# Scan output and second experts as one pipeline over eight groups, with their weights loaded during the scan

## What was changed

`scan_output` and `stage_experts1` become one function, `stage_tail`. The weights of both are loaded by the SyncE queue at the start of the scan, into tiles that outlive it; to make room, the weights of the first layer are freed before the scan. Moments and norm coefficients are taken group by group. While the experts of group n run, the projection of group n + 2 is done between the steps of the experts, and the routing of group n + 1 as before. GpSimd makes the normalised and gated tile `v` of every group but the first. ScalarE takes over three copies out of PSUM that VectorE did, and a Sqrt in each group. The third routing weight rides in an empty block of `parts`, so four transposes of each group are dropped. TensorE is three experts behind in place of two, with four `scaled` buffers in place of three, and all loops of this part are unrolled. The diff, cut to its core:

```diff
+        tail_weights(nc, g, sb)          # in stage_scan1: tiles that outlive the scan
         scan_inputs(nc, g, uz, dt, xd, a)
         scan_states(nc, g, uz, dt, xd, a)
-        scan_output(nc, g, uz, dt)
+        stage_tail(nc, g, uz, dt)
...
+        @block.sync                      # in scan_states
+        def _(sp):
+            load_tail_weights(g, sp)
...
+LAG = 3
+        # GpSimd
+            def finish(m):
+                done = (m - 1) * V_STEPS
+                pool.wait_ge(coef, chain_base(m - 2) + chain_steps(m - 2))
+                if m >= 2:
+                    pool.wait_ge(vT_psum, 2 * (m - 2) + 2)
+                for k in range(GT):
+                    nc.gpsimd.tensor_scalar(v[m % 2][:, k, :], y[:, m * GT + k, :], rs[:, m, GT + k:GT + k + 1],
+                                            sh[:, m, GT + k:GT + k + 1], ALU.mult, ALU.add).then_inc(v_step, 1)
+                pool.wait_ge(v_step, done + GT)
+                nc.gpsimd.tensor_tensor(v[m % 2][:, :, :], v[m % 2][:, :, :], every(ln_g), ALU.mult).then_inc(v_step, 1)
...
+                nc.gpsimd.tensor_tensor(v[m % 2][:, :, :], v[m % 2][:, :, :], skip[m % 2][:, :, :], ALU.add).then_inc(v_step, 1)
...
+                nc.gpsimd.tensor_tensor(v[m % 2][:, :, :], v[m % 2][:, :, :], gated(m % 2, m), ALU.mult).then_inc(v_step, 1)
...
+            skips(0)
+            skips(1)
+            finish(1)
+            for m in range(2, NG):
+                skips(m)
+                finish(m)
         # TensorE
             def turn_weights(n):
                 pe.wait_ge(route, n * ROUTE_STEPS + ROUTE_STEPS)
                 for k in range(GT):
-                    tr(m_ps[:, k * P:(k + 1) * P], parts[:, k, :, :], g.ident[:, :])
-                for k in range(GT):
-                    ins = tr(n_ps[0:ME, k * P:(k + 1) * P], weight[:, k, 2, :], g.ident[:, :])
+                    ins = tr(m_ps[:, k * P:(k + 1) * P], parts[:, k, :, :], g.ident[:, :])
...
+            def group(n):
                 for j in range(MC):
-                    spread_weight(n, p, j)
-                    if j >= 2:
-                        expert(n, j - 2)
-                    elif prev:
-                        expert(n - 1, MC - 2 + j)
+                    spread_weight(n, j)
+                    if j >= LAG:
+                        expert(n, j - LAG)
+                    elif n:
+                        expert(n - 1, MC - LAG + j)
+                    if n + 2 < NG:
+                        if j == 2:
+                            turn_v(n + 2, 0)
+                        if j == 4:
+                            turn_v(n + 2, 1)
+                        if j == 6:
+                            project(n + 2)
+                    if j == ME + LAG - 1:
+                        bias(n)
+                        if n:
                             turn_out(n - 1)
...
+            turn_v(0, 0)
+            turn_v(0, 1)
+            project(0)
             turn_x(0)
-            address(0, 0)
+            address(0)
             rank(0)
+            turn_v(1, 0)
+            turn_v(1, 1)
+            project(1)
             turn_weights(0)
-            group(0, 0, False, True)
-            with pe.Fori(0, NG // 2 - 1) as i:
-                group(i * 2 + 1, 1, True, True)
-                group(i * 2 + 2, 0, True, True)
...
+            for n in range(NG):
+                group(n)
         # ScalarE, in each group
+                if n:
+                    copy_y(n - 1)
+                if n + 2 < NG:
+                    copy_vT(n + 2, 0)
+                if n + 1 < NG:
+                    copy_xT(n + 1)
+                if n + 2 < NG:
+                    copy_vT(n + 2, 1)
+                if n + 1 < NG:
                     copy_address(n + 1)
+                if n + 2 < NG:
+                    sqrt(n + 2)
                 act.wait_ge(product, n * MC + ME)
                 nc.scalar.activation(hT[:, :], h_ps[:, :], ACT.Gelu).then_inc(h_sb, 1)
+                if n + 1 < NG:
                     exps(n + 1)
+                    copy_weights(n + 1)
         # VectorE
+            def routing_next(n, j):
+                if j == 0:
+                    norm(n, (0, 1))
+                if j == 1:
+                    norm(n, (2, 3))
+                if j in (9, 10):
+                    lists(n, j - 9)
+                if j in (11, 12):
+                    marks(n, j - 11)
+                if j == 14:
+                    exponents(n)
...
+            def moments_next(c, j):
+                if j in (2, 3) and has_y(c):
+                    y_stats(c + 2, (2 * (j - 2), 2 * (j - 2) + 1))
+                if j == 7:
+                    add_projected(c)
+                    x_stats(c)
+                if j == 8:
+                    chain_a(c)
+                if j == 9:
+                    chain_b(c)
+                if j == 10:
+                    chain_c(c)
+                if j == 13:
+                    chain_d(c)
+                if j == 14:
+                    chain_e(c)
+
+            y_stats(0, range(GT))
+            chain(-2)
+            first_v()
...
+            exponents(0)
+            add_projected(1)
+            x_stats(1)
...
+            for n in range(NG):
                 for j in range(MC):
+                    scale(n, j)
+                    if n + 2 < NG:
+                        moments_next(n + 2, j)
+                    if n + 1 < NG:
+                        routing_next(n + 1, j)
+                    if n and j == 20:
                         add_out(n - 1)
```

More of the change, by code:

```diff
@@ L1972, in _ @@
                         unit(i * 2 + p, p, q)
[L1975 to L2106, removed]
@@ L2111, with tail_weights @@
 MC = 2 * ME
-def stage_experts1(nc, g):
-    with ExitStack() as ctx:
[L2123 to L2129, removed]
+THIRD = 3 * ME
+LAG = 3
+def tail_weights(nc, g, sb):
+    g.tail = Ctx()
+    g.tail.ln_g, g.tail.ln_b, g.tail.d_p = sb("ln_g", [P, DI]), sb("ln_b", [P, DI]), sb("d_p", [P, DI])
+    g.tail.w_o = sb("w_o", [P, DB, D])
+    g.tail.w_a, g.tail.w_z = sb("w_a", [P, MA]), sb("w_z", [MA, NR * ME])
+    g.tail.w, g.tail.b2 = sb("w", [P, MC, P]), sb("b2", [P, D])
+    g.tail.spread = sb("spread", [P, MC, P], BF16)
+    g.tail.loaded, g.tail.b2_zero = nc.alloc_semaphore("tail_loaded"), nc.alloc_semaphore("tail_b2_zero")
@@ new lines, with load_tail_weights @@
+TAIL_LOADS = 10
+def load_tail_weights(g, sp):
+    tw = g.tail
+    for dst, name in ((tw.ln_g, "ln_g"), (tw.ln_b, "ln_b"), (tw.d_p, "D_param")):
+        row = g.dram[f"L1_attn_{name}"].rearrange("(a n) -> a n", a=1)
+        sp.dma_start(dst[:, :], row.to_broadcast([P, DI])).then_inc(tw.loaded, 16)
+    sp.dma_start(tw.w_o[:, :, :], g.dram["L1_attn_W_out_T"].rearrange("(c p) n -> p c n", p=P)).then_inc(tw.loaded, 16)
+    sp.dma_start(tw.w_a[:, :], g.dram["L1_ffn_P_w_T"]).then_inc(tw.loaded, 16)
+    sp.dma_start(tw.w_z[:, :], g.dram["L1_U_T"]).then_inc(tw.loaded, 16)
+    sp.dma_start(tw.spread[:, :, :].rearrange("r e n -> r (e n)"), g.dram["c_spread1"]).then_inc(tw.loaded, 16)
+    sp.dma_start(tw.w[:, 0:ME, :], g.dram["L1_W1_T"]).then_inc(tw.loaded, 16)
+    sp.dma_start(tw.w[:, ME:MC, :], g.dram["L1_W2_T"]).then_inc(tw.loaded, 16)
+    sp.wait_ge(tw.b2_zero, 1)
+    sp.dma_start(tw.b2[THIRD:THIRD + ME, :], g.dram["L1_ffn_b2"]).then_inc(tw.loaded, 16)
+    sp.wait_ge(tw.loaded, 16 * TAIL_LOADS)
@@ new lines, in stage_tail @@
+def stage_tail(nc, g, uz, y):
+    with ExitStack() as ctx:
+        sem = sem_maker(nc, g, "tl")
+        sb, ps = tensor_makers(nc, ctx, "tl")
+        tw = g.tail
+        ln_g, ln_b, d_p, w_o, w_a, w_z, w, b2, spread = (tw.ln_g, tw.ln_b, tw.d_p, tw.w_o, tw.w_a, tw.w_z, tw.w, tw.b2,
+                                                         tw.spread)
+        skip = [sb(f"skip{p}", [P, GT, DI]) for p in range(2)]
+        v = [sb(f"v{p}", [P, GT, DI]) for p in range(2)]
+        vT = sb("vT", [P, 2, BANK])
+        both = sb("both", [P, 2 * GT, 6])
+        lnw = sb("lnw", [P, 4, 2 * GT])
+        rs, sh = sb("rs", [P, NG + 2, 2 * GT]), sb("sh", [P, NG + 2, 2 * GT])
@@ L2141, in stage_experts1 @@
         w3T = [sb(f"w3T{p}", [P, TOK]) for p in range(2)]
-        scaled = [sb(f"scaled{k}", [P, TOK]) for k in range(3)]
+        scaled = [sb(f"scaled{k}", [P, TOK]) for k in range(4)]
         hT, yT = sb("hT", [P, TOK]), sb("yT", [P, TOK])
-        m_ps, n_ps = ps("m_ps", [P, BANK]), ps("n_ps", [P, BANK])
+        t_ps, m_ps = ps("t_ps", [P, BANK]), ps("m_ps", [P, BANK])
         w_ps = [ps(f"w_ps{k}", [P, BANK]) for k in range(3)]
         h_ps, y_ps, o_ps = ps("h_ps", [P, BANK]), ps("y_ps", [P, BANK]), ps("o_ps", [P, BANK])
-        w_in, ln_step, ready = sem("w_in"), sem("ln_step"), sem("ready")
+        pads, moments, coef, root = (sem(n) for n in ("pads", "moments", "coef", "root"))
+        skip_step, v0_step, v_step = sem("skip_step"), sem("v0_step"), sem("v_step")
+        vT_psum, vT_sb, q_psum, mid_sb = (sem(n) for n in ("vT_psum", "vT_sb", "q_psum", "mid_sb"))
```

(284 more changed lines are left out.)

100 lines of the change are left out of this document (36 added, 64 removed).

## The program it belongs to

```python
# after the scan: y, u, silu(z) are (128, 32, 256)
yn = (y - mu) * rsqrt(var + 1e-5) * ln_g + ln_b
y = (yn + D_param * u) * silu(z)
x = x + einsum('ble,de->bld', y, W_out)

# second experts, on layernorm(x) as 4096 rows of 128
xa = xf @ P_w.T
C1, C2, C3 = (route(xa, U, k=3) for U in (U1, U2, U3))   # softmax over the top 3 of 12
h = gelu(sum_e C1[:, e] * (xf @ W1[e].T), approximate=False)
y = sum_e C2[:, e] * (h @ W2[e].T) + C3 @ b2
x = x + y
```

## Baseline

| | us |
|---|---|
| median of 3 executions | 1990.7 |
| lowest and highest | 1988.94 and 1991.46 |
| profiled execution, its own time | 1989.05 |
| span of the profile | 1987.2 |
| busy in the span: TensorE (PE) | 1602.9 |
| busy in the span: VectorE (DVE) | 1403.6 |
| busy in the span: ScalarE (ACT) | 989.3 |
| busy in the span: GpSimd (POOL) | 484.3 |

### One profiled run, no edit

The page is one execution under the profiler, slowest core; times in us unless marked ns, Lnnn a source line. Parts: engine busy times, 40 slices in busy tenths (PEclk is TensorE's granted clock), DMA queues, the critical chain, the costliest instruction groups (busy, mean ns, idle before and its releaser), DMA issues. The chain is left out here.

```text
span 1987.2 us, 37884 instructions
## 1 busy us (share of the span) xinstructions
PE 1602.9 (81%) x11056; PEld 1044.5 (53%) x11056; DVE 1403.6 (71%) x3795; ACT 989.3 (50%) x2687; POOL 484.3 (24%) x503
## 2 busy tenths in 40 slices
PE   6999999999998997888967845776776433698998
PEld 3666666666664554555645744565665433243443
DVE  5777777777775665666864447999999855576775
ACT  3666666666663332333322258999999410111110
POOL 1111111111111010000001107888888551000000
PEclk9999999999999998998988977889888766799999
DMA  4111011110109100001660000000000000000000
GB/s 128 33 32 30 23 32 32 32 32 21 32 12 292 47 0 1 1 0 54 195 202 0 0 0 0 1 0 1 1 0 0 11 0 21 28 6 11 6 6 16
DMA packets 69349, 66.54 MB, mean 33 GB/s; under 512 B 5695, under 2 KB 66834, under 8 KB 69266
## 3 DMA queue, kind: packets, MB, share of 16 engines
q1 hardware_dynamic: 66598, 64.00, 10.7%
q10 hardware_dynamic: 2668, 1.62, 0.3%
HBM read 61.41 MB, written 4.19 MB: 33 GB/s over the span
## 5 line engine op out<-in xcount | busy, mean ns | idle before, releaser
L1962 PE MATMUL ss_y_ps<-ss_h,ss_diag 128*128 128x256 f32 x1024 | 266.1, 424 | 132.1 <-ACT sc_dt L1880 92.0
L1962 PEld LDWEIGHTS ss_y_ps<-ss_h,ss_diag 128*128 128x128 f32 x1024 | 217.2, 215 | 180.7 <-issue 93.9
L595 ACT ACTIVATE x_probs<-x_probs,x_neg_max 128x257 f32<-128x257 f32 x512 | 253.6, 498 | 63.2 <-DVE x_neg_max L696 63.2
L696 DVE CUSTOM_DVE_ANT_0 x_probs<-x_s_ps,x_mask_b 128x257 f32<-128x257 f32 x512 | 187.2, 422 | 132.6 <-PE x_s_ps L403 132.6
L1864 ACT ACTIVATE ss_decay<-sc_dt,sc_a 128x256 f32 (+1 forms) x496 | 207.1, 473 | 1.8 <-DVE ss_h L1927 1.8
L1918 DVE SCALAR_TENSOR_TENSOR ss_decay<-ss_decay,ss_h 128x1024 f32<-128x1024 f32 x124 | 152.3, 1228 | 29.3 <-ACT ss_decay L1864 29.1
L1874 ACT ACTIVATE ss_come<-ss_dtu,sc_xd 128x256 f32<-128x256 f32 x384 | 163.1, 507 | 6.6 <-POOL ss_dtu L1820 6.6
L1834 POOL TENSOR_TENSOR ss_diag<-all_ident,sc_xd 128x512 f32<-128x512 f32 x128 | 160.7, 1256 | 11.4 <-PE ss_y_ps L1962 1.4
L413 PE MATMUL x_pT_ps<-all_ident,x_probs 128*128 128x128 f32 x1024 | 162.0, 281 | 0.6 <-DVE x_pT L703 0.6
L703 DVE COPY x_pT<-x_pT_ps 128x512 f32<-128x512 f32 x256 | 161.2, 668 | 0.0
L1927 DVE CUSTOM_DVE_ANT_0 ss_h<-ss_come,ss_decay 128x1024 f32<-128x1024 f32 x124 | 149.9, 1209 | 0.0
(11 more groups left out here) (363 smaller groups left out, 3110.2 us busy)
## 6 DMA issues: line engine op xcount, KB each, us to landing
x_ctx_t<-ctxT SPq DMA_DIRECT2D x48, 514.0 KB, 3.8
kept_ctx_t<-ctxT SPq DMA_DIRECT2D x16, 514.0 KB, 7.9
kept_ctx_n<-ctx SPq DMA_DIRECT2D x16, 512.0 KB, 8.4
x_ctx_n<-ctx SPq DMA_DIRECT2D x16, 512.0 KB, 4.0
all_x<-x SPq DMA_DIRECT2D x4, 512.0 KB, 7.3
x_mid<-all_x SPq DMA_DIRECT2D x32, 64.0 KB, 3.8
all_x<-x_mid SPq DMA_DIRECT2D x4, 512.0 KB, 7.5
out<-all_x SPq DMA_DIRECT2D x8, 256.0 KB, 2.0
```

The lines of the kernel that those rows point to most:

```text
L595: ins = nc.scalar.activation(probs[p][:, n, :], probs[p][:, n, :], ACT.Exp, scale=-1.0, bias=neg_max[p][:, n:n + 1], accum_out=sums[p][:, ...
L696: vec.tensor_tensor_reduce(probs[p][:, n, :], s_ps[:, c, 0:S2], mask_b[:, :], -1.0, -MASKED, ALU.add, ALU.min, neg_max[p][:, n:n + 1]).the ...
L1962: ins = nc.tensor.matmul(y_ps[p][:, 0:DI], diag[q][:, m, :], h[q][:, m, :], start=(q == 0 and m == 0), stop=(q == NQ - 1 and m == NH - 1))
```

## Expected

The prediction took waits from engine to engine to bound the stretch after the scan, and TensorE to bound the groups. Its terms summed as 1990.7 - 90 + 14 = 1915 us, range 1892 to 1938.

## Timing with the edit

The edit saved 2.4% of the run time.

The changed kernel takes 1941.26 us (median of 4, 1938.04 to 1945.75), against 1989.82 us for the kernel before beside it: a ratio of 0.9758, 95% interval 0.9736 to 0.9781. It is faster by 48.6 us, where 75.7 us were forecast.

A forecast was written before the change was run, and what follows sets the result against it.

The forecast's parts named there:

- The gain: From the scan's end to the experts' first spread weight, only group 0's needs and a wait remain: 139 to 49 us.
- The give-back: In the eight groups of experts, added work on TensorE and VectorE makes them 289 us in all, 14 more.
- the step that failed: In the groups of experts, GpSimd at 2.35 us a pass needs under 20 us and is not the limit.
- The length of a group: Six groups of experts take 37 us each and the last two near 33.5, where each took near 34.4.
- 2.7 us more on TensorE: In six groups, eight transposes and 16 matmul instructions are added and four transposes dropped: about 2.7 us.
- a crowded VectorE order: In six groups VectorE gains moments, an addition and coefficients, loses three copies; its first half takes 19 us, as TensorE's.
- TensorE's longer lag: In the groups, the longer lag hides little, as VectorE's first half is as long as TensorE's, 19 us.
- The way to slower: Crowded VectorE makes each expert step a round trip of spread, scale and product: groups 51 us, kernel 2034 us; slower 0.04.

## Review

### Why the prediction was half right

The forecast was 1915 us, range 1892 to 1938, and 1941.3 us were measured. The way and most of the gain came as forecast; the price paid in the groups of experts did not.

**The gain: the serial output stage went under the experts.** The prediction said that the stretch from the scan's end to the experts' first step waits from engine to engine, and that only the work for the first group, and a wait for the second group's projection, would be left of it: 49 us of 139, a gain of 90. By the trace the stretch took 143.5 us, as the prediction had its start 4 us late, and 56.7 us are left: a gain of 87, and this is the main cause of the measured speed-up. TensorE runs 67 instructions in the stretch where it ran 215; the rest of its work stands between the steps of the experts. That 56.7 lies near 49 is in part luck: 15 us of it are waits on GpSimd, told next, that the prediction did not have, so the work alone is nearer 42 us. The early load of the weights has a share in it: with the loads put back to the start of the merged stage the kernel took 1954.8 us, 13.5 us more.

**The give-back: the step that failed.** The prediction said of GpSimd that, at 2.35 us a pass, it "needs under 20 us in a group and is not the limit". Its time was right (13.9 us busy in a group), and what followed from it was wrong. The groups gave back 40 us, not 14, because small VectorE steps (copies, casts, additions, multiplications) with both ends in SBUF stand still while a GpSimd pass is under way. In four groups the passes started just as VectorE came to the second half of the routing. Then a cast of 96 elements took 2.29 us in place of 0.21, five such steps took 9.9 us together in place of 1.2, TensorE idled for 7.9 us, and its granted clock was 0.60 in the 5.6 us after that. From Gelu to Gelu these groups took 45.2, 44.8, 44.6 and 40.5 us, and the next one, with the same work on TensorE but no GpSimd pass, 33.9 us.

The trace of the kernel before already held the sign. Two of its rows, ahead of the experts (start, length, engine, line, operation), and the mean of the same step in the experts' own norm, with no GpSimd pass beside it:

```profile
1581.44 2.34 POOL L2011 TENSOR_TENSOR so_skip<-so_skip,so_ln_b 128x1024 f32<-128x1024 f32 x1
1581.47 2.37 DVE L97 TENSOR_TENSOR so_lnw<-all_bn 128x32 f32<-128x32 f32 x1
```

```profile
L97 DVE TENSOR_TENSOR e_lnw<-all_bn 128x32 f32<-128x32 f32 x1 | 0.2, 208 | 0.0
```

Behind a GpSimd pass, 32 elements took 2.37 us; without one, 0.21.

Two runs show that this is the cause. With GpSimd's passes narrowed to 8 of 256 columns, and every instruction of the other engines kept, the period from Gelu to Gelu fell to 34.0 us and the kernel to 1887.0 us. With all of GpSimd's work kept, but started at moments at which VectorE has few of these steps, the period was 33.9 to 34.7 us and the kernel took 1898.5 us, 43 us less than the changed kernel. The second run also excludes that GpSimd slows others whenever it runs. Not all of the 43 us lie in the four groups: the way from the first spread weight to the first Gelu, where normalising steps met a pass, shrank from 27.3 to 21.3 us as well.

The section "SBUF: two separate sides" of the page "SBUF — State Buffer" of the Trainium skill states this as a rule: VectorE and GpSimd share a pair of SBUF ports as an exclusive lock, held for a whole instruction. By that rule a VectorE operation in a mode that uses two ports, or with two SBUF inputs where the GpSimd operation reads SBUF as well, waits for a GpSimd operation that started first, and the other way round. The trace agrees: a waiting step ends with the GpSimd pass of about 2.35 us, and the multiplication with an operand in PSUM keeps its 0.69 us beside a pass.

**The length of a group without these waits.** The prediction gave six of the groups 37 us each, for 2.7 us more on TensorE and a crowded VectorE order. TensorE did gain work (33.3 us busy in a group of 33.9, against 31.7 in one of 34.2 before), but it fills waits that groups had before. With GpSimd's passes moved to other moments, the time from the first spread weight to the end was 269.8 us, 5 less than before the change, not 14 more. So the work was put too high, and the waits were left out; in the stretch ahead of the groups likewise, where the waits make up 15 of 56.7 us, and 45.5 us were left once most of them were gone with the narrowed passes. The two errors pull in opposite ways: with the passes narrowed, and nearly all waits gone, the kernel took 1887.0 us, which is below the forecast range. What TensorE's longer lag, the copies moved to ScalarE and the dropped transposes gave, each by itself, is not shown.

**The way to slower**, in which every expert step becomes a round trip of three engines and groups take 51 us, did not come about: VectorE's multiplications by the routing weight kept 0.68 us, and TensorE's waits for them in a group of 45.2 us come to 1.8 us, against 8.0 us for the end of the routing.

### What to carry to other kernels

Work that is moved to GpSimd is not free because GpSimd has time: list VectorE's short SBUF-to-SBUF copies, casts, additions and multiplications that will run beside it, and count for each up to one GpSimd pass, since each can meet a new one. Let such passes start by a semaphore that VectorE signals where a run of steps with PSUM operands, or of moments and top-k steps, begins; here that was worth 43 us with no work removed. In a profile, look for an operation whose mean grows while its size does not, as the cast did from 0.21 to 1.25 us: here it was waiting, although it was booked as busy.

### What the runs showed of the hardware

A wait of this kind is recorded as busy time of VectorE, not as idle time: VectorE's busy time of a group was 35.23 us beside whole GpSimd passes and 25.95 us beside narrowed ones, for the same 97 instructions. Moments, maximum, replacement and reciprocal steps kept their length beside GpSimd passes (in the changed kernel, beside passes, a reciprocal of 12 elements 0.22 us at 1664.11 us, twelve maximum steps 1.21 us at 1615.10 us, four moments 0.87 us at 1596.43 us). It works both ways, and wide operations lose as well: in the run with the weights loaded at the start of the merged stage, GpSimd's first skip pass, which started 0.05 us behind a VectorE pass, took 3.39 us in place of 2.35, and two of VectorE's passes over a gated tile 3.29 and 3.26 us in place of 1.22. And a stall elsewhere is paid twice on TensorE: after 7.9 us without work its granted clock was 0.60 for the next 5.6 us.
